# A graph network's edge tasks: the four tasks without gathered rows stand at other positions of a unit

## The edit

The four tasks without gathered rows of each unit, from unit 3 on, stand at positions 1, 5, 9 and 13 instead of 3, 7, 11 and 15. The supertiles that they take, and the order in which the others are gathered, stay as they were. All engines read the order from this one function.

```diff
@@ tasks_of
             for n in range(16):
                 j, r = divmod(n, 4)
-                order.append((j, None) if r == 3 else (DENSE + 3 * j + r, 3 * j + r))
+                order.append((j, None) if r == 1 else (DENSE + 3 * j + r - (r > 1), 3 * j + r - (r > 1)))
             return order
```

## What the kernel has to compute

```python
h = relu(layernorm(x))
h = relu(h @ pre_w1 + pre_b1) @ pre_w2 + pre_b2
msg = relu(h[src] @ conv_w + conv_b)
agg = segment_sum(msg, dst)                       # 412,500 rows of 256
out = relu(concat([h, agg]) @ post_w1 + post_b1) @ post_w2 + post_b2
x = x + tanh(out)
h = relu(layernorm(x))
x = x + segment_sum(h[col][col], row)             # 16 features; row, col = src, dst
```

## Where the time went without the edit

| what | before |
|---|---|
| time, median of 3 runs | 3500.75 us (3495.33 to 3505.66) |
| the profiled execution's own time | 3496.03 us |
| its span | 3494.0 us |
| mean granted clock of TensorE | 0.899 |
| TensorE matmul busy | 2849.0 us (82%) |
| VectorE busy | 2800.0 us (80%) |
| ScalarE busy | 1502.7 us (43%) |
| GpSimd busy | 2441.7 us (70%) |
| HBM traffic | 231 GB/s over the span |

### One profiled run, no edit

How to read it: one execution, slowest core, us unless ns; L and a number is a source line. 1 busy time by engine, 2 the same in 40 slices (tenths; PEclk the granted TensorE clock), 3 DMA queues, 4 the chain that set the end, 5 groups by cost and what they waited for, 6 DMA issues and landing times.

```text
span 3494.0 us, 80957 instructions
## 1 busy us (share of the span) xinstructions
PE 2849.0 (82%) x28955; PEld 2176.6 (62%) x28968; DVE 2800.0 (80%) x3728; ACT 1502.7 (43%) x2114; POOL 2441.7 (70%) x2566
## 2 busy tenths in 40 slices
PE   7946677789889888888888888798898887987775
PEld 5834455567666676667666576676676665765554
DVE  6978766679878888888988888898888888667764
ACT  3522334345455455455445454454454554441111
POOL 3247777777777776777777777777777776777773
PEclk9967888889999999999999999999999999998657
DMA  7346777788788788888888888888888887887675
GB/s 186 145 126 165 222 230 233 214 249 265 231 253 270 226 272 250 234 261 272 238 251 250 237 258 261 242 266 240 247 264 238 253 262 225 264 269 188 178 183 135
DMA packets 425274, 808.34 MB, mean 231 GB/s; under 512 B 250354, under 2 KB 251634, under 8 KB 424224
## 3 DMA queue, kind: packets, MB, share of 16 engines
q0 software_dynamic: 162432, 497.45, 48.8%
q1 hardware_dynamic: 248677, 304.78, 29.3%
q10 hardware_dynamic: 13776, 0.81, 0.3%
HBM read 750.42 MB, written 54.99 MB: 231 GB/s over the span
## 4 chain that ended last, share of the span: by engine, by line
PE 28%; DVE 21%; POOL 15%; DMA 15%; issue 14%; ACT 4%; DVEq 3%; SPq 0%; POOLq 0%; ACTq 0%
POOL gat_f L818 15%; PE ps L1802 11%; DMA gat_f<-msg_table,idx 9%; DVE onehots L1375 8%; PE ps L1776 4%; DMA over<-msg_table 4%; PE ps L1753 4%; DVE onehots L1373 2%; ACT over L936 2%; DVEq L1384 2%; PE ps L1788 2%; DVE over L1408 2%; PE ps L1765 2%; DVE over L1406 1%; PE ps L1869 1%
## 5 line engine op out<-in xcount | busy, mean ns | idle before, releaser
L818 POOL DMA_INDIRECT gat_f<-msg_table,idx x2520 | 2389.7, 948 | 945.1 <-issue 702.8
L1375 DVE TENSOR_TENSOR onehots<-ps,key 128x2352 bf16<-128x2352 f32 x403 | 1045.8, 2595 | 0.0
L1802 PE MATMUL ps<-over 128*128 128x272 bf16 x6468 | 867.4, 294 | 126.1 <-ACT over L936 78.3
L1802 PEld LDWEIGHTS ps<-over 128*128 128x128 bf16 x6468 | 656.5, 103 | 303.4 <-ACT over L936 79.4
L1753 PE MATMUL ps<-gat_f,onehots 128*64 128x256 bf16 x7560 | 571.3, 297 | 303.4 <-DMA gat_f<-msg_table,idx 238.4
L936 ACT ACTIVATE over<-over 128x1088 bf16<-128x1088 uint8 (+1 forms) x308 | 696.2, 2260 | 11.7 <-issue 10.1
L1753 PEld LDWEIGHTS ps<-gat_f,onehots 128*64 128x64 bf16 x7560 | 415.1, 118 | 435.2 <-issue 324.4
L926 ACT ACTIVATE over<-ps 128x392 uint8<-128x392 f32 x748 | 370.6, 495 | 733.7 <-PE ps L1788 729.8
L1776 PE MATMUL ps<-onehots 128*128 128x294 bf16 x3224 | 547.8, 319 | 36.8 <-DVE over L1386 34.3
L1386 DVE TENSOR_TENSOR over<-ps,over 128x128 f32 x315 | 90.6, 288 | 564.0 <-PE ps L1765 501.7
L1373 DVE TENSOR_TENSOR onehots<-ps,slo 128x1024 bf16<-128x1024 f32 x403 | 488.9, 1213 | 4.9 <-DVE over L1420 3.6
(11 more groups left out here) (225 smaller groups left out, 1882.8 us busy)
## 6 DMA issues: line engine op xcount, KB each, us to landing
over<-msg_table SPq DMA_DIRECT2D x154, 768.0 KB
over<-msg_table SPq DMA_DIRECT2D x154, 576.0 KB
gat_f<-msg_table,idx POOLq DMA_INDIRECT x2520
count_table<-cnt SPq DMA_DIRECT2D x403, 73.5 KB
c_batch<-count_table SPq DMA_DIRECT2D x154, 178.5 KB
msg_table<-onehots SPq DMA_DIRECT2D x24, 768.0 KB, 3.2
packed_list<-packed_list SPq DMA_DIRECT2D x7, 362.5 KB, 6.4
over<-count_table SPq DMA_DIRECT2D x2, 955.5 KB
```

The lines of the kernel that those rows point to most:

```text
L818: pool.indirect_dma_start(gat[:, i % 2 * TILES + k, :], None, msg_table, bass.IndirectOffsetOnAxis(ap=idx[:, i, k:k + 1], axis=0))\
L1375: dve.tensor_tensor(oh_key[:, s, :, :], iota_ps.unsqueeze(1).to_broadcast([P, TILES, CNT]), key[:, at].unsqueeze(2).to_broadcast([P, TILES ...
L1802: last = pe.matmul(ps[:, 1 + half, 0:2 * SLOTS], rows_in[:, q % 2, j, at:at + P], staged[:, q % 2, j, :], start=(q == 0 and j == 0 and par ...
```

## On the chip

Change in run time: +1.1%.

The kernel with the tasks at positions 1, 5, 9 and 13 took 3535.74 us (median, 3533.53 to 3548.96) against 3500.75 us: 35 us slower by the medians. The ratio taken from all executions is 1.0112, 95% interval 1.0090 to 1.0134, which would be 39 us.

The account below looks back on a forecast made before the run. The prediction took gathering on GpSimd to set most of the pace, with the count of gathers unchanged. Half of a 28 us wait, 14 us, less about 5 us from spacing, gave 3500 + 9, about 3509 us, range 3468 to 3550.

Parts of the forecast that it names:

- its three outcomes: Whole kernel: chances of 0.28 faster, 0.30 within 0.3%, and 0.42 slower.
- the 9 us of the forecast's sum: Whole kernel: 14 us for the new wait, less about 5 us from the better spacing, added to 3500 us.
- The main cause: TensorE, position 14: the network's product with the aggregate waits for addition 10, now belonging to that same position's turn.
- The term that was mis-sized: TensorE, position 14: product starts about 1.3 us later in some 22 units, 28 us if all showed.
- The share that shows: Wait at position 14: part hidden by TensorE's one-hot waits and gathers coming last; half taken, 14 us.
- The hiding that the forecast named: TensorE after position 14: it already waited 0.87 us for one-hots soon after, and gathers often come last.
- The gain from better spacing: TensorE, positions 12 to 14 and 0: light tasks 13 and 1 break the 1.94 us extras; about 5 us less.
- The way to the other side: GpSimd waits fall by a third, new wait hides behind gathers: about 3455 to 3470 us; chance of faster 0.28.
- Its 45 us: GpSimd: a third of its 91.4 us of waits behind TensorE's sums removed, scaled to the whole span.

## Looking back

### Why the prediction was right, and which term was mis-sized

The change moved the four light tasks of a 16-task unit from positions 3, 7, 11, 15 to 1, 5, 9, 13 and made the kernel 35 us slower, 3535.74 against 3500.75 us. The forecast was 3509 us, and slower was the likeliest of its three outcomes, with a chance of 0.42. The range of 3468 to 3550 us held the time, but it was wide: the loss was four times the 9 us of the forecast's sum.

- **The main cause was named ahead of the run, and it is shown.** TensorE's product with the aggregate at position 14 waits until VectorE has made the tenth addition of the unit; an addition follows a turn, the products in which TensorE turns a task's sums. With the tasks moved, that is the addition of the turn that TensorE has just issued at the same position, instead of the turn one position earlier. TensorE's idle time before that product grew from 2.6 to 56.9 us. With the product moved to position 15, in the new order, the kernel took 3498.22 us (ratio 1.0010, 0.9986 to 1.0035): the whole loss is gone. With the wait alone put into the old order it took 3517.32 us (1.0068, 1.0044 to 1.0093): more than half of the loss is there without any task moved.
- **The term that was mis-sized is that wait.** The forecast took about 1.3 us in each of 22 units, 28 us in all, from one turn and its addition in the first unit of a pair. Measured were 54.3 us. Between 1000 and 3000 us the wait was 1.72 to 1.73 us in the first units and 2.75 to 4.16 us in the second, because VectorE makes the addition only after building the next task's one-hots and a group of window one-hots, and TensorE, with no table product at these positions, comes to the wait early. A second unit of the kernel before would have warned: there the product started at 1687.67 us and the addition of the turn ahead of it was done at 1690.15, 2.5 us later. With 1.3 us in half of the 22 units and 2.5 us in the other half the sum would have been about 42 us, an estimate from these rows and still short of the 54.3. The kernel repeats in pairs of units, and one unit is not a sample of both.
- **The share that shows was taken as half, without a run behind it.** Against the kernel that differs only in having the product one position later, the change cost 36 us (ratios 1.0112 and 1.0010, of 3500 us; the two profiled executions differ by 49 us) for 54.6 us more idle time before the product (56.9 less 2.3): two thirds or more. Half of the 54.3 us would have given 3528 us. The hiding that the forecast named is in the trace: TensorE's waits for one-hots ahead of its sums, 46.0 us over the span before, were 27.3 us with the change and 55.4 us with the product moved to position 15. But there is no fixed share: with the old order and the product alone moved to position 15, TensorE waited 28.9 us longer for additions, ahead of its counting products, and the time stayed at 3497.28 us (ratio 1.0003, 0.9984 to 1.0021). There the counts go ahead of the product, and in a first unit of a pair they began 1.85 us after the turn's start, against 2.18 us in the kernel before; with the wait alone put into the old order the counts stand behind wait and product, and began 3.94 us after it. That this delay is what costs the time, and not the idle time itself, fits the three runs but is not shown.
- **The gain from better spacing is not there.** The forecast took 5 us off because the light tasks break the run of products at positions 12 to 14. With the wait taken out, the new order took as long as the old one, and GpSimd waited 87.2 us behind TensorE's sums from 1000 to 3000 us, against 91.4 us. The new order does spare TensorE waits for other additions (34.3 us before, 1.0 us with the product moved), but that did not show in the time; why not was not tried.
- **The way to the other side**, in which GpSimd's waits behind TensorE's sums shrink by a third and the new wait hides behind gathers, did not happen: from 1000 to 3000 us these waits grew from 91.4 to 139.0 us with the change, and were 87.2 us with the product moved to position 15, so with the wait at position 14 TensorE frees the buffers of gathered rows later. Its 45 us were also too many: over the whole span these waits were 113.1 us before, and a third of that is 38 us.

The Trainium skill says under "Perfetto Trace Analysis", Optimization Strategy, to look for the gaps between an engine's slices and find the semaphore that it waits on and the instruction that updates it. The trace agrees: the largest gap that was new, 44.3 us before line 1879 from 1000 to 3000 us, named the addition of line 1386, and that led to the constant 10 in the program.

### What to carry to other kernels

When tasks are moved in a program whose engines meet through counted semaphores, go through every wait with a constant that stands at a fixed position and ask which instruction now brings the count to it, and how long before the wait it was issued; here a slack of one whole task became none, and moving the waiting work one position on gave back all of it. Size such a wait by what the engine that answers still has queued ahead of the answer, not by the duration of the answer, and do it for every kind of iteration in the repeating pattern. Do not turn an added wait into time at a fixed rate: here 54.6 us ahead of a product, with the next task's work queued behind it, cost 36 us, and 28.9 us of the same engine's waits for the same additions, ahead of a light task's counts, cost nothing that could be measured. Try the wait alone, and ask what stands behind it.

### What the runs showed of the hardware that was not expected

**The clock after the wait.** The four matrix multiplications of the product took 1.94 us in 31 of the 32 products of the kernel before from 1000 to 3000 us. With the change those behind the wait took up to 3.78 us. The granted clock, by stretch (columns: length, busy time of each engine, clock, share of transfers, GB/s):

```profile
1700.00:1708.00 8.00, 6.29 (x53) 4.02 (x50) 7.87 (x9) 2.88 (x7) 5.87 (x8) 1.00 0.79 232
1708.00:1712.20 4.20, 0.12 (x2) 0.00 (x0) 4.20 (x6) 0.00 (x0) 3.29 (x4) 0.72 0.66 158
1712.30:1716.00 3.70, 3.70 (x6) 1.16 (x6) 3.09 (x5) 0.00 (x0) 2.79 (x4) 0.50 0.65 188
```

While TensorE idled the clock fell from full, 1.00 in the 8 us before, and the product ran at 0.50, the 1.2 GHz level. The Trainium skill, "TensorE: Matmul & The Clock Gate", What's actually happening, says that the engine runs at 2.4 or 1.2 GHz by how busy it has been; the trace agrees with 1.00 and 0.50. Over the whole span the product's busy time grew by 17.7 us with the change, from 103.1 to 120.8 us. It is not shown that this added to the time, and how the loss divides between the wait and the slower product stays open: with the product moved to position 15 it ran at 1.94 us, but the sums at that place then met the low clock, 2.62 us instead of 1.50 after 2.40 us of idle time, with 0.58 granted in the stretch around them:

```profile
1698.84 2.62 PE L1753 MATMUL ps<-gat_f,onehots 128*64 128x256 bf16 x24 [2.40 <-DVE onehots L1375]
```

**The turn of the loop.** The pairs of units in the middle run in a loop of eight iterations. In the kernel before VectorE stood 20.2 us in seven gaps in which the profile shows nothing that it waited for, and with the change 22.3 us in seven; TensorE stood 3.72 to 4.56 us in such gaps before the sums at all seven places with the change (28.3 us), and 4.15 to 4.48 us at four of them before (17.3 us). That these are the seven turns of the loop is concluded from their number and their place; no run unrolled it.
